# Four adjacency tiles of layer 1's first graph convolution are loaded one stage earlier, into the queries' space

## The diff under test

QT lives until the end of `gcn`. Four adjacency tiles, each 125 x 3125 bf16, are views of its bytes and serve as the stage's four buffers. In `mix_tail_l1` SyncE waits until group 0's attention matmuls are done and GpSimd has copied groups 1 to 4, loads tiles 0 to 3 into these views, and waits for them before the stage ends. `gcn` issues no loads for tiles 0 to 3, and ScalarE waits for one landing fewer on each buffer. From tile 4 on nothing differs.

```diff
-FRONT_SEMS, ..., TAIL1_SEMS, ... = ..., 10, ...
+FRONT_SEMS, ..., TAIL1_SEMS, ... = ..., 14, ...
...
@@ mix_tail_l1
+        tile_in = [m.sem(f"tile_in{i}") for i in range(4)]
...
             sp.wait_ge(w_in, 32 + START)
+            sp.wait_ge(a_done, GROUP + START)
+            sp.wait_ge(qt_ready, GROUPS - 1 + START)
+            for i in range(4):
+                rows_dma(sp, K.tiles_in[i], K.adj[i:i + 1].rearrange("t p n -> (t p) n"), tile_in[i])
+            for i in range(4):
+                sp.wait_ge(tile_in[i], 32 + START)
...
@@ gcn
-        adj = [m.sb(f"adj{i}", (ROWS, TILES * ROWS), BF16) for i in range(4)]
+        adj = K.tiles_in
...
-            load_tiles(sp, adj, K.adj, arrived, widened)
+            load_tiles(sp, adj, K.adj, arrived, widened, loaded=True)
...
-                act.wait_ge(arrived[c], (j + 1) * 32 + START)
+                act.wait_ge(arrived[c], j * 32 + START)
...
@@ program
-                with ExitStack() as queries:
-                    K.QT = sb(queries, "QT1", (128, KC, NODES))
-                    front(...)
-                    mix_tail_l1(nc, K, D)
+                K.QT = sb(early, "QT1", (128, KC, NODES))
+                K.tiles_in = [K.QT[0:ROWS, i // 2, :].bitcast(BF16)[:, (i % 2) * NODES:(i % 2 + 1) * NODES] for i in range(4)]
+                front(...)
+                mix_tail_l1(nc, K, D)
                 gcn(nc, K, D)
```

More of the change, by code:

```diff
@@ L51 @@
 BANKS = (range(152, 200), range(200, 248))
-FRONT_SEMS, ADJ_SEMS, MIX_SEMS, UP_SEMS, TAIL_SEMS, ROUTE_SEMS, EXPERTS_SEMS, TAIL1_SEMS, GCN_SEMS, PROJECT_SEMS, GAT_SEMS = 25, 35, 48, 12, 12, 26, 30, 10, 10, 15, 16
+FRONT_SEMS, ADJ_SEMS, MIX_SEMS, UP_SEMS, TAIL_SEMS, ROUTE_SEMS, EXPERTS_SEMS, TAIL1_SEMS, GCN_SEMS, PROJECT_SEMS, GAT_SEMS = 25, 35, 48, 12, 12, 26, 30, 14, 10, 15, 16
 LN_EPS = 1e-5
@@ L2642, in program @@
                 K.Yp = sb(early, "Yp1", (ROWS, TILES, 2 * C), F32R)
-                with ExitStack() as queries:
-                    K.QT = sb(queries, "QT1", (128, KC, NODES))
-                    front(nc, K, "front1", D["L1_gnn_W1"], C, D["L1_mix_Wkv"], D["L1_mix_Wq"], K.DINV,
-                          x_landed=x_landed, next_sems=TAIL1_SEMS)
-                    mix_tail_l1(nc, K, D)
+                K.QT = sb(early, "QT1", (128, KC, NODES))
+                K.tiles_in = [K.QT[0:ROWS, i // 2, :].bitcast(BF16)[:, (i % 2) * NODES:(i % 2 + 1) * NODES] for i in range(4)]
+                front(nc, K, "front1", D["L1_gnn_W1"], C, D["L1_mix_Wkv"], D["L1_mix_Wq"], K.DINV,
+                      x_landed=x_landed, next_sems=TAIL1_SEMS)
+                mix_tail_l1(nc, K, D)
                 gcn(nc, K, D)
```

## The computation

```python
def _gcn_conv(x, W, b, src, dst, n):
    xw = x @ W
    deg = jax.ops.segment_sum(jnp.ones(src.shape[0], x.dtype), dst, num_segments=n)
    dinv = jnp.where(deg > 0, jax.lax.rsqrt(deg), 0.0)
    norm = dinv[src] * dinv[dst]
    agg = jax.ops.segment_sum(xw[src] * norm[:, None], dst, num_segments=n)
    return agg + b
...
xn = _layernorm(x, axis=-1)
x = x + _L1_gnn_ref(xn, edge_index, ...) + _L1_mix_ref(xn[None], ...)[0]   # graph branch + linear attention
x = x + _L1_ffn_ref(_layernorm(x, axis=-1)[None], ...)[0]                  # 16 experts, top 2
```

## Where the time went without the edit

| what | before |
|---|---|
| median of 3 runs (lowest, highest) | 2441.77 us (2439.7, 2443.43) |
| the profiled execution: its time, its span | 2444.18 us, 2442.5 us |
| TensorE busy, whole span | 2006.0 us (82%) |
| VectorE, ScalarE, GpSimd busy | 1509.7, 1023.3, 486.7 us |
| chain that ended last, TensorE's part | 14% of the span, all of it in the last stage's lines |
| convolution matmuls, L2261, x625 | 147.7 us busy, 399 ns each, 13.1 us of idle before them, ended by ScalarE's widening |
| widening, L2251, x25 | 70.6 us busy, 2823 ns each |

### Its profile

The page is one execution under the profiler, slowest core; times in us unless marked ns, Lnnn a source line. Parts: engine busy times, 40 slices in busy tenths (PEclk is TensorE's granted clock), DMA queues, the critical chain, the costliest instruction groups (busy, mean ns, idle before and its releaser), DMA issues. The chain is left out here.

```text
span 2442.5 us, 41519 instructions
## 1 busy us (share of the span) xinstructions
PE 2006.0 (82%) x12047; PEld 1622.9 (66%) x12047; DVE 1509.7 (62%) x3962; ACT 1023.3 (42%) x1839; POOL 486.7 (20%) x486
## 2 busy tenths in 40 slices
PE   6938888788895246999598699759999974999998
PEld 3526666656642145888455577548888864999998
DVE  3479999788727785333265522369999847344443
ACT  4525555545501022666353144246666630333332
POOL 1001000066600001555320000000000000354443
PEclk9979999977896557999798899889999976999999
DMA  2023343410090151222500154202122063643232
GB/s 67 0 63 113 124 128 118 127 51 1 23 244 16 33 156 46 66 66 65 125 20 7 45 149 128 60 15 65 54 61 62 15 198 118 175 103 73 47 47 35
DMA packets 90491, 190.03 MB, mean 78 GB/s; under 512 B 13711, under 2 KB 58272, under 8 KB 90410
## 3 DMA queue, kind: packets, MB, share of 16 engines
q1 hardware_dynamic: 72746, 157.63, 22.5%
q0 software_dynamic: 17664, 31.47, 6.2%
HBM read 124.54 MB, written 64.52 MB: 77 GB/s over the span
## 5 line engine op out<-in xcount | busy, mean ns | idle before, releaser
L1978 PEld LDWEIGHTS experts_ps_h<-experts_xt,experts_up 128*128 128x128 f32 x2944 | 347.3, 194 | 28.6 <-issue 24.3
L1978 PE MATMUL experts_ps_h<-experts_xt,experts_up 128*128 128x128 f32 x2944 | 356.7, 278 | 4.7 <-ACT experts_xt L2012 2.3
L2584 PE MATMUL gat_ps_o<-Y,gat_prob_t 125*125 125x256 f32 x1250 | 273.9, 379 | 0.0
L2584 PEld LDWEIGHTS gat_ps_o<-Y,gat_prob_t 125*125 125x125 f32 x1250 | 232.7, 188 | 33.8
L2069 DVE COPY experts_up<-up 128x1024 f32 (+1 forms) x184 | 123.0, 698 | 213.7 <-ACT experts_hid L2022 142.4
L1233 PE MATMUL adj_ps_w<-adj_one_k,adj_one_s 128*125 128x500 bf16 x1000 | 178.6, 305 | 81.3 <-DVE adj_one_k L1164 58.8
L1990 PE MATMUL experts_ps_o<-experts_down,experts_hid 128*128 128x256 f32 x960 | 226.8, 379 | 0.3 <-ACT experts_hid L2022 0.3
L2037 ACT ACTIVATE experts_down<-down 128x1024 f32 (+1 forms) x120 | 138.8, 1157 | 139.3 <-DVE experts_out L2087 76.4
L1990 PEld LDWEIGHTS experts_ps_o<-experts_down,experts_hid 128*128 128x128 f32 x960 | 173.1, 190 | 19.2 <-issue 0.5
L1233 PEld LDWEIGHTS adj_ps_w<-adj_one_k,adj_one_s 128*125 128x125 bf16 x1000 | 98.3, 138 | 131.2 <-DVE adj_one_k L1164 61.9
L1937 POOL DMA_INDIRECT experts_rows<-expert_rows,slot_src x120 | 130.5, 1088 | 252.6 <-POOLq L1556 216.7
(11 more groups left out here) (365 smaller groups left out, 3792.9 us busy)
## 6 DMA issues: line engine op xcount, KB each, us to landing
adjacency<-adj_tile SPq DMA_DIRECT2D x25, 683.6 KB
adjacency_t<-adj_tile_t SPq DMA_DIRECT2D x25, 683.6 KB
adj_in<-adjacency_t SPq DMA_DIRECT2D x25, 683.6 KB
gcn_adj<-adjacency SPq DMA_DIRECT2D x25, 683.6 KB
cnt<-adjacency_t SPq DMA_DIRECT2D x25, 683.6 KB
up<-in_L_ffn_w SPq DMA_DIRECT2D x32, 512.0 KB
down<-in_L_ffn_w SPq DMA_DIRECT2D x16, 512.0 KB
expert_rows<-route_row SPq DMA_DIRECT2D x10, 560.0 KB
```

The source lines that it names most:

```text
L1978: last = nc.tensor.matmul(ps[:, h * 128:(h + 1) * 128], w[:, k * H + h * 128:k * H + (h + 1) * 128], xt[b][:, k, :], start=(k == 0), stop= ...
L2584: last = nc.tensor.matmul(ps_o[b][0:ROWS, 0:C], prob_t[:, s * ROWS:(s + 1) * ROWS], K.Y[:, s, :], start=(s == 0), stop=(s == TILES - 1))
```

## Timing with the edit

New time over old: 0.9975, so close to no change.

| | before | changed | ratio, 95% interval |
|---|---|---|---|
| the comparison on record, 12 runs each | 2444.39 us (2439.70 to 2447.85) | 2437.54 us (2435.27 to 2441.88) | 0.9975 (0.9966 to 0.9984) |
| again, with the first experiments | 2445.17 us (25 runs) | 2435.30 us (12 runs) | 0.9960 (0.9947 to 0.9973) |
| a third time | 2442.01 us (16 runs) | 2436.78 us (12 runs) | 0.9976 (0.9965 to 0.9987) |
| span of the profiled execution | 2442.5 us | 2435.7 us | |

The change is faster by about a quarter of a percent: by 6.1 us on record (0.0025 x 2444.39, interval 3.9 to 8.3), by 9.8 and 5.9 us in the two repeats, 7.3 us in the mean of the three. (The ratio isn't that of the medians, which differ by 6.9, 9.9 and 5.2 us.) The time on record, 2437.54 us, is 1.0 us above the range that was forecast; of the repeats one lies inside it and one 0.3 us above.

A forecast was written before the change was run, and what follows sets the result against it. Engines wait for the first adjacency tile, then TensorE bounds the convolution stage at about 5.9 us a tile. The earlier start's 8.8 us less, with 0 to 2 us more from the clock, gave 2432.8 us, range 2429.0 to 2436.5.

The forecast's parts named there:

- The wait and its end: Convolution stage's start: the wait for the first tile's landing goes, entry and a 2.81 us widening stay; TensorE 8.2 to 9.4 us earlier.
- The transfers off the path: Attention stage: four early tile loads, 3.05 MB in 12 us, land near 1374, some 17 us before the stage would end.
- the term for TensorE's clock: First convolution tile: its 1.9 us loss to the fallen clock expected to stay; 0 to 2 us more gain if the clock holds.
- The chance of the other side: Attention stage: transfers one after another, 38 us to about 1398, hold its end and slow reads: 2446 us; chance of slower 0.03.

The follow-up runs named there:

- the first experiments: The set in which the unaltered changed kernel was run again as a control on the same chip as the next three kernels: 2435.30 us, ratio 0.9960.

## Looking back

### Why the prediction was right in its mechanism and missed its range

The main cause of the measured gain: TensorE no longer waits for the first adjacency tile to land. It starts the convolution 3.5 us after attention's last result in all three profiles of the changed kernel, where it started 12.5 and 12.6 us after it in the two of the kernel before: 9.1 us sooner. With TensorE's start put off again by 8.6 us, all else of the change kept, the one execution took 2445.34 us, and the gain was gone.

The wait and its end. The forecast said that the wait for the first tile's landing was the only thing removed, that a stage entry and one widening of 2.8 us remain, and that TensorE starts 8.2 to 9.4 us sooner. Right: 9.1 us.

The transfers off the path. Forecast: done about 17 us before the attention stage ends, at no cost. Right: added to the old kernel for nothing, the four transfers ran at 234 GB/s, were done 18 us ahead of the end, and left the time at 0.9994 of before (0.9984 to 1.0004).

How much of the change is needed. With tile 0 alone loaded early the gain was 6.6 us (ratio 0.9973, 0.9960 to 0.9985), and TensorE waited 0.4 us for tile 1. So the other three early loads bring little in this kernel, where tile 0 is itself late and slow.

The step that failed is the term for TensorE's clock, which falls to half while the engine stands still. I wrote that the first tile's loss to the fallen clock would stay as it was or go away, "0 to 2 us more from the clock". It grew in two of the changed kernel's three profiles and was 0.9 us larger in the mean. The first tile took 9.0, 9.0 and 7.75 us in the changed kernel, 8.6 in the mean, against 7.8 and 7.6 before, and 6.2 us in both kernels when extra matmuls kept the granted clock at 1.00 through the gap.

The fallen clock thus costs the changed kernel 1.5 to 2.8 us and cost the old one 1.4 to 1.6 (not 1.9: that was reckoned from the steady 5.9 us of a tile, and not from a first tile at full clock). The new gap of 3.9 us is still long enough for the clock to fall, and it fell within a microsecond before TensorE's start or just at it. In the old kernel the low stretch lasted 13.7 us, but 10 of them passed while TensorE stood still anyway; in the changed kernel it lasted 6.8, 6.8 and 3.4 us, and 6.1, 6.1 and 3.4 of them fell on matmuls. Each of them cost the first tile 0.45 us.

Taken over both stages up to the next stage's first transposition, the changed kernel is 8.5 us shorter (160.2, 160.1 and 158.3 us from attention's end, against 168.3 and 167.7), not 8.8 to 10.8: 9.1 us from the hand-over, less 0.9 in the first tile, plus 0.4 because the 24 tiles behind it take 139.5 us and not 139.9, which no run explains. A further 0.6 us went in the stage behind, which takes 57.9 to 58.2 us from that transposition to the next stage's first VectorE instruction instead of 57.4 and 57.5; no run isolated why.

The clock's term is not the larger part of the miss. Of the 4.7 us between the forecast 2432.8 and the 2437.54 on record, 2.6 us are the starting point and 2.1 us the gain (6.9 us between the medians, 9.0 forecast). The rest of the miss is scatter, which the range left too little room for. The forecast set out from 2441.77 us, the median of three runs; the kernel before then gave 2444.39, 2445.17 and 2442.01 us in larger sets. The gain itself came out as 6.1, 9.8 and 5.9 us in three comparisons, while from attention's end to the start of the `gat` stage the profiles give 7.8 us in the mean (218.4, 218.3 and 216.2 us against 225.7 and 225.1). The forecast gain of 9.0 us (2441.77 to 2432.8; the sum names 8.8, so 0.2 us of it are the clock's) lies just outside the interval of the comparison on record (3.9 to 8.3) and inside that of the second (6.6 to 13). A range of plus 3.7 us around an absolute time was narrower than its starting point was known, and whether a set of runs fell inside it was luck: 2435.30 us did, 2436.78 and 2437.54 did not.

The chance of the other side. The way to a slower end, transfers that hold the stage's end until about 1398 and slow attention's reads by a third, did not happen: in the changed kernel they had landed by 1376, 17 us before attention ended. Its price of 2446 us does not come out of its own terms either: reads slowed by a third over 30 us put the end off by 10 us, less the 8.8 us gained, which is 2443 us.

### What to carry to other kernels

Where a stage's end and the next one's start are a barrier, look at what the first instruction behind it waits for: one early transfer of what comes first gave nearly the whole gain here (6.6 us), and the work between landing and TensorE (here a 2.8 us widening on ScalarE) should go over the barrier too. That left TensorE idle for 0.8 us, kept the clock up and brought 13.2 us (ratio 0.9946, 0.9929 to 0.9963) where the change alone brought 9.8 on the same chip, a difference that the profile shows better than the whole time, whose intervals overlap; with the next stage's weights treated alike, 17.6 us. But the two don't add up by themselves: a kernel that starts the first tile at once is done with it 6.5 us behind the attention stage's end, and with one early load alone the second tile was ready only after 12.2 us. So by estimate, which no run has tried, the second must be loaded early too. When a gap in front of TensorE is shortened but not closed, count no gain from the clock, and when the time forecast is absolute, take its range at least as wide as the scatter of the few runs it starts from.

### What the runs showed of the hardware

The length of the low clock behind a gap isn't a property of the program. The same changed kernel spent 6.1 us at 0.50 behind TensorE's start in two executions and 3.4 us in a third, and over all kernels the first tile took 7.6 to 9.0 us behind idle times of 3.9 to 13 us, in no order. The Trainium skill says of this, in "TensorE: Matmul & The Clock Gate", section "What's actually happening", that the number of slow matmuls at a start varies from run to run of the same kernel; the traces here agree, with 9.0, 9.0 and 7.75 us for the same 25 matmuls.

What each microsecond at 0.50 costs is steady: in nine profiles the first tile's 25 matmuls took 0.45 to 0.46 us more for each. Idle times of 0.8 us left the clock at 1.00 in the four profiles that have them; in the four with 3.9 us it fell each time.

Transfers at 234 GB/s into on-chip memory beside the attention stage did not slow the instructions beside them that were read: VectorE's additions took 425 ns in their stretch and in the same stretch of the kernel before, which has no transfers there, TensorE's projection matmuls 386 and 385 ns. ScalarE's widening took 2.81 to 2.83 us with transfers beside it and without.
